# Sixteen graph blocks computed once before the span loop, and the last column sums spread over three engines

### Which function is being tuned?

```python
A = (dist == 1).astype(X.dtype) + jnp.eye(N, dtype=X.dtype)
nrm = jnp.maximum(jnp.sqrt(jnp.sum(X * X, axis=1)), EPS)
sim = X @ X.T / (nrm[:, None] * nrm[None, :])
m = (A + sim) * 0.5
d = jnp.exp(jnp.diagonal(m) - jax.nn.logsumexp(m, axis=1))
out = jax.nn.relu(X * d[:, None])
```

### What does the change do?

The products of blocks sixteen away are made once, for rows 0 to 15, ahead of span 0, in four groups of four blocks (g, g+4, g+8, g+12) into banks 4 to 7, each group as soon as its parts of `HM` and `MH` are turned. ScalarE makes four exponentials of 512 columns, which go straight into blocks 16 to 31 of `colacc` (those are no longer cleared). VectorE sums them along the free dimension into `row16` and adds this to the first 16 row sums behind the loop. Span 1 waits for the last of the four exponentials. The last copy of `HM`, VectorE's, gets a semaphore of its own (`HM_end`).

Behind the loop, blocks 16 to 31 of `colacc` are transposed and summed by ScalarE (16 activations of 128 columns with an accumulated sum), blocks 8 to 15 are transposed and reduced by VectorE (two reductions), and for blocks 0 to 7 TensorE multiplies each block by a column of ones (eight products with one column). x2R's half 1 goes to channels between the transposes, its half 0 once VectorE has read the column products from bank 2.

```diff
@@ -239,7 +239,7 @@
         rsS, simii = small[:, 192:224], small[:, 224:256]
         colsum = small[:, 300:332]
         shift2 = small[:, 376:378]
-        o2, far_out = cut(0, 2048), cut(2048, 2048)
+        o2, summed = cut(0, 2048), cut(2048, 2048)
 
 
         x3S = cut(16384, 2048)
@@ -269,8 +269,6 @@
         def image_rows(b):
 
             return view(x3_bank(b // 4), 64 * (b % 4), [(256, 4), (1, 64)])
-
-        COL_PIECES = (16, 20, 24, 28, 0, 4, 8, 12)
 
         CONV_PAIRS, QUADS = 3, 4
 
@@ -477,7 +475,8 @@
 
             sp.dma_start(x2R, dram(scratch_x2, 0, [(64, P), (8192, 32), (1, 64)])).then_inc(sem("x2R_in"), 16)
 
-            sp.wait_ge(sem("HM"), 4)
+            sp.wait_ge(sem("HM"), 3)
+            sp.wait_ge(sem("HM_end"), 1)
             sp.wait_ge(sem("MH"), 4)
             for t in (HM, MH):
                 sp.dma_start(t[:, 4096:6144], t[:, 0:2048]).then_inc(sem("wrap_in"), 16)
@@ -653,8 +652,8 @@
             pool.wait_ge(sem("masked"), 9)
             fold_rows(7, 8)
             pool.wait_ge(sem("window_done"), 1)
-            pool.memset(colacc[:, 0:REACH * P], 0.0).then_inc(sem("col_near"), 1)
-            pool.memset(colacc[:, REACH * P:NODE_BLOCKS * P], 0.0).then_inc(sem("col_far"), 1)
+            pool.memset(colacc[:, 0:8 * P], 0.0).then_inc(sem("col_near"), 1)
+            pool.memset(colacc[:, 8 * P:REACH * P], 0.0).then_inc(sem("col_far"), 1)
             pool.memset(apad, 0.0).then_inc(sem("apad_zero"), 1)
 
 
@@ -874,11 +873,19 @@
                 act.activation(view(HM, q * P, [(4 * P, 8), (1, P)]), view(turned(q, 0), 0, [(P, 8), (1, P)]),
                                ACT.Copy).then_inc(sem("HM"), 1)
 
+            def far_quarter(g):
+
+                return view(colacc, (REACH + g) * P, [(4 * P, 4), (1, P)])
+
             def span_exp(i, k):
                 act.wait_ge(sem("span_done"), i + 1)
                 act.activation(E[k], ps[:, (k % 2) * 2048:(k % 2 + 1) * 2048], ACT.Exp, scale=0.5 / SPLIT ** 2,
                                accum_out=rowsum[:, bass.ds(i, 1)]).then_inc(sem("exp_done"), 1)
 
+            for g in range(4):
+                act.wait_ge(sem("far_done"), g + 1)
+                act.activation(far_quarter(g), view(bank(4 + g), 0, [(P, 4), (1, P)]), ACT.Exp,
+                               scale=0.5 / SPLIT ** 2).then_inc(sem("far_exp"), 1)
             for i in range(4):
                 span_exp(i, i)
             with act.Fori(1, NODE_BLOCKS // 4) as it:
@@ -886,18 +893,14 @@
                     act.wait_ge(sem("col_near"), 4 * it + k - 2)
                     span_exp(4 * it + k, k)
 
-            for t in range(2):
-                for i in range(REACH):
-                    if t == 0 and i == 0:
-                        act.wait_ge(sem("far_done"), 4)
-                    elif t == 1 and i % 4 == 0:
-                        act.wait_ge(sem("far_done"), 5 + i // 4)
-                    c, row = i * P, REACH * (1 - t) + i
-                    act.activation(far_out[:, c:c + P], ps[:, c:c + P], ACT.Exp, scale=0.5 / SPLIT ** 2,
-                                   accum_out=row16[:, row:row + 1]).then_inc(sem("far_exp"), 1)
-                if t == 0:
-                    act.wait_ge(sem("simii"), 1)
-                    act.activation(dexp, simii, ACT.Exp, scale=0.5 / SPLIT ** 2, bias=half[:, :]).then_inc(sem("dexp"), 1)
+            act.wait_ge(sem("simii"), 1)
+            act.activation(dexp, simii, ACT.Exp, scale=0.5 / SPLIT ** 2, bias=half[:, :]).then_inc(sem("dexp"), 1)
+            for m in range(4):
+                act.wait_ge(sem("col_turned"), m + 1)
+                for i in range(4):
+                    b = 4 * m + i
+                    act.activation(summed[:, b * P:(b + 1) * P], view(bank(2 + m), i * P, [(1, P)]), ACT.Identity,
+                                   accum_out=colsum[:, REACH + b:REACH + b + 1]).then_inc(sem("high_summed"), 1)
             act.wait_ge(sem("table"), 3)
             load_table(ACT.Sqrt)
             root(rstd, pvar)
@@ -1250,9 +1253,13 @@
             low_half(3)
             for q in range(1, 4):
                 keep_turned(MH, q, 1, "MH")
-            keep_turned(HM, 3, 0, "HM")
+            keep_turned(HM, 3, 0, "HM_end")
             link(dve.tensor_tensor(out=simii, in0=n2, in1=rsS, op=ALU.mult))
             dve.tensor_tensor(out=simii, in0=simii, in1=rsS, op=ALU.mult).then_inc(sem("simii"), 1)
+            for g in range(4):
+                dve.wait_ge(sem("far_exp"), g + 1)
+                dve.tensor_reduce(view(row16, g, [(4, 4)]), view(colacc, (REACH + g) * P, [(4 * P, 4), (1, P)]), AX.X,
+                                  ALU.add).then_inc(sem("far_rows"), 1)
 
             def add_span(i, k):
 
@@ -1282,15 +1289,21 @@
             for i in range(REACH + 1, NODE_BLOCKS):
                 add_wrapped(i)
 
-            for m, b in enumerate(COL_PIECES):
-                dve.wait_ge(sem("col_turned"), m + 1)
-                dve.tensor_reduce(colsum[:, b:b + 4], view(bank(4 + m % 4), 0, [(P, 4), (1, P)]), AX.X,
+            dve.wait_ge(sem("exp_done"), NODE_BLOCKS)
+            dve.wait_ge(sem("far_rows"), 4)
+            link(dve.tensor_tensor(out=rowsum[:, 0:REACH], in0=rowsum[:, 0:REACH], in1=row16[:, 0:REACH], op=ALU.add))
+            for m in range(2):
+                b = 8 + 4 * m
+                dve.wait_ge(sem("col_turned"), 5 + m)
+                dve.tensor_reduce(colsum[:, b:b + 4], view(bank(6 + m), 0, [(P, 4), (1, P)]), AX.X,
                                   ALU.add).then_inc(sem("col_summed"), 1)
-            dve.wait_ge(sem("far_exp"), 32)
             dve.wait_ge(sem("dexp"), 1)
-            link(dve.tensor_tensor(out=Ssum, in0=rowsum, in1=row16, op=ALU.add))
-            dve.wait_ge(sem("col_summed"), 8)
-            link(dve.tensor_tensor(out=Ssum, in0=Ssum, in1=colsum, op=ALU.add))
+            dve.wait_ge(sem("col_summed"), 2)
+            dve.wait_ge(sem("high_summed"), REACH)
+            dve.tensor_tensor(out=Ssum[:, 8:32], in0=rowsum[:, 8:32], in1=colsum[:, 8:32], op=ALU.add)
+            dve.wait_ge(sem("low_summed"), 8)
+            dve.tensor_tensor(out=Ssum[:, 0:8], in0=rowsum[:, 0:8], in1=bank(2, 8), op=ALU.add).then_inc(sem("low_read"), 1)
+            dve.wait_ge(sem("low_read"), 1)
             link(dve.reciprocal(Ssum, Ssum))
             dve.tensor_tensor(out=view(Ssum, 0, [(4, 8), (1, 4)]), in0=view(Ssum, 0, [(4, 8), (1, 4)]),
                               in1=view(dexp, 0, [(1, 8), (8, 4)]), op=ALU.mult).then_inc(sem("scale_ready"), 1)
@@ -1581,9 +1594,6 @@
                         ins = pe.transpose(view(turned(q, which), P * j, [(1, P)]),
                                            view(hm, (8 * q + j) * 192 + 64 * which, [(1, P)]), ident16)
                     ins.then_inc(sem("turn_done"), 1)
-            pe.wait_ge(sem("HM"), 4)
-            pe.wait_ge(sem("MH"), 4)
-
             def half_products(dst, i, col, n):
 
                 w = HM[:, i * P:(i + 1) * P]
@@ -1604,8 +1614,21 @@
                         ins = pe.matmul(bank(b0, edges.ap[1][1]), identS, edges, start=False, stop=True)
                 ins.then_inc(sem("span_done"), 1)
 
+            for g in range(4):
+                pe.wait_ge(sem("MH"), g + 1)
+                if g < 3:
+                    pe.wait_ge(sem("HM"), g + 1)
+                else:
+                    pe.wait_ge(sem("HM_end"), 1)
+                for i in range(4):
+                    b = 4 * i + g
+                    ins = half_products(view(bank(4 + g), i * P, [(1, P)]), b, (b + REACH) * P, P)
+                ins.then_inc(sem("far_done"), 1)
+
             even, odd = adj16[:, 0:3 * P], adj16[:, 3 * P:6 * P]
             for k in range(4):
+                if k == 1:
+                    pe.wait_ge(sem("far_exp"), 4)
                 span(k, k, (even, odd)[k % 2])
             pe.wait_ge(sem("wrap_in"), 32)
             with pe.Fori(1, NODE_BLOCKS // 4 - 1) as it:
@@ -1614,38 +1637,12 @@
             for k, edges in enumerate((even, odd, adj_last, adj16[:, 3 * P:4 * P])):
                 span(NODE_BLOCKS - 4 + k, k, edges)
 
-            def far(t, g):
-
-                for i in range(4 * g, 4 * g + 4):
-                    ins = half_products(view(ps, i * P, [(1, P)]), i + REACH * (1 - t), (i + REACH * t) * P, P)
-                ins.then_inc(sem("far_done"), 1)
-
-            def turn_columns(m, spans):
-
-                pe.wait_ge(sem("col_far"), spans + 1)
-                pe.wait_ge(sem("col_near"), spans + 1)
-                if m >= 4:
-                    pe.wait_ge(sem("col_summed"), m - 3)
+            def turn_columns(m, first):
+
                 for i in range(4):
-                    b = COL_PIECES[m] + i
-                    ins = pe.transpose(view(bank(4 + m % 4), i * P, [(1, P)]), colacc[:, b * P:(b + 1) * P], ident)
+                    b = first + i
+                    ins = pe.transpose(view(bank(2 + m), i * P, [(1, P)]), colacc[:, b * P:(b + 1) * P], ident)
```

(39 more changed lines are left out.)

### What does the profiler show before the change?

The page is one execution under the profiler, slowest core; times in us unless marked ns, Lnnn a source line. Parts: engine busy times, 40 slices in busy tenths (PEclk is TensorE's granted clock), DMA queues, the critical chain, the costliest instruction groups (busy, mean ns, idle before and its releaser), DMA issues.

```text
span 309.2 us, 8539 instructions
## 1 busy us (share of the span) xinstructions
PE 275.0 (89%) x3522; PEld 167.1 (54%) x3522; DVE 263.3 (85%) x380; ACT 160.3 (52%) x297; POOL 123.4 (40%) x169
## 2 busy tenths in 40 slices
PE   7797999489799999999799989759999999998993
PEld 7446989227454443466465654644434343347682
DVE  8878999897976599999948876994999999999783
ACT  1396322024250999940000003597899888999440
POOL 8301999973800679999995007000000000000000
PEclk9999999989999999999999999799999999999999
DMA  3512110000000000000000000363000000000004
GB/s 97 157 42 61 30 43 6 2 0 0 3 0 0 0 1 2 4 4 4 5 2 4 4 5 0 136 139 136 1 0 0 0 0 0 0 2 0 2 2 137
DMA packets 6680, 7.99 MB, mean 26 GB/s; under 512 B 2292, under 2 KB 4852, under 8 KB 6644
## 3 DMA queue, kind: packets, MB, share of 16 engines
q1 hardware_dynamic: 6036, 6.73, 7.3%
q10 hardware_dynamic: 608, 0.75, 0.8%
HBM read 4.33 MB, written 2.10 MB: 21 GB/s over the span
## 4 chain that ended last, share of the span: by engine, by line
PE 45%; ACT 13%; DVE 13%; issue 12%; POOL 12%; ACTq 1%; DMA 1%; DVEq 0%; POOLq 0%
PE ps L1344 9%; PE ps L1358 9%; POOL arena L622 9%; PE ps L1601 7%; PE ps L1482 5%; PE ps L1496 5%; PE ps L1379 3%; POOL arena L612 3%; ACT arena L896 3%; ACT arena L879 2%; DVE arena L1280 1%; PE ps L1687 1%; DMA xs<-in_x 1%; ACT arena L688 1%; ACT arena L868 1%
## 5 line engine op out<-in xcount | busy, mean ns | idle before, releaser
L1601 PE MATMUL ps<-arena 128*128 (+1 forms) x256 | 63.4, 380 | 6.2 <-ACT arena L879 4.9
L879 ACT ACTIVATE arena<-ps 128x2048 f32<-128x2048 f32 x32 | 60.1, 1878 | 7.6 <-PE ps L1601 7.6
L1601 PEld LDWEIGHTS ps<-arena 128*128 (+1 forms) x256 | 24.3, 97 | 40.6 <-issue 14.1
L1263 DVE TENSOR_TENSOR arena<-arena 128x1024 f32 (+3 forms) x34 | 36.6, 1151 | 4.0 <-ACT arena L879 4.0
L1164 DVE TENSOR_TENSOR turns<-arena,ps 128x896 f32<-128x896 f32 (+2 forms) x30 | 32.8, 1150 | 6.0 <-PE ps L1496 6.0
L622 POOL TENSOR_TENSOR arena<-arena 128x768 f32<-128x768 f32 x18 | 34.6, 1954 | 2.7 <-ACT arena L782 2.4
L1344 PE MATMUL ps<-turns,k 128*128 128x512 f32 x80 | 34.7, 593 | 0.0
L1358 PE MATMUL ps<-arena 64*64 64x240 f32 (+3 forms) x576 | 30.2, 363 | 4.1 <-issue 2.3
L1280 DVE TENSOR_TENSOR arena<-arena 128x1024 f32<-128x1024 f32 (+13 forms) x30 | 32.2, 1148 | 0.3
L1358 PEld LDWEIGHTS ps<-arena 64*64 64x64 f32 x576 | 27.8, 178 | 7.4 <-issue 4.8
L841 ACT ACTIVATE xs<-ps 128x512 f32<-128x512 f32 x2 | 1.2, 595 | 53.4 <-DVE stats L1188 53.4
(11 more groups left out here) (239 smaller groups left out, 513.4 us busy)
## 6 DMA issues: line engine op xcount, KB each, us to landing
scratch_x<-xs SPq DMA_DIRECT2D x4, 256.0 KB
arena<-arena SPq DMA_DIRECT2D x2, 512.0 KB, 3.2
xs<-in_x SPq DMA_DIRECT2D x8, 64.0 KB
xs<-in_x ACTq DMA_DIRECT2D x8, 64.0 KB
out<-arena SPq DMA_DIRECT2D x2, 256.0 KB, 2.3
arena<-in_toep SPq DMA_DIRECT2D x8, 56.0 KB, 2.0
out<-arena SPq DMA_DIRECT2D x3, 128.0 KB, 2.5
arena<-in_toep SPq DMA_DIRECT2D x1, 320.0 KB, 5.4
```

The source lines that it names most:

```text
L879: act.activation(E[k], ps[:, (k % 2) * 2048:(k % 2 + 1) * 2048], ACT.Exp, scale=0.5 / SPLIT ** 2, accum_out=rowsum[:, bass.ds(i, 1)]).then ...
L1263: dve.tensor_tensor(out=cc, in0=cc, in1=E[k][:, lo * P:hi * P], op=ALU.add).then_inc(sem(name), 1)
L1601: ins = pe.matmul(bank(b0 + q), w, m[:, bass.ds(i * P + 512 * q, 512)], start=(t == 0), stop=(t == 1 and q > 0))
```

### What were the times without the change?

| | before |
|---|---|
| median of 3 runs | 312.88 us (312.36 to 314.15) |
| the profiled execution | 310.97 us |
| its span, first to last instruction | 309.2 us |
| mean granted TensorE clock | 0.989 |
| busy: PE, DVE, ACT, POOL | 275.0, 263.3, 160.3, 123.4 us |

### What happened to the run time?

The edit saved 0.57% of the run time.

The changed kernel takes 310.96 us (median of 11 runs, 309.23 to 312.63) where the kernel before, on the same chip, takes 312.86 (11 runs): a ratio of 0.9943, 95% interval 0.9916 to 0.997. Twelve more executions later gave 310.8 and 0.9945 (0.9918 to 0.9972). The forecast of 310.7 and its range held; three terms of its sum did not, and cancelled but for half a microsecond, which is luck.

The account below looks back on a forecast made before the run. No one engine bounds the whole: VectorE's adds fill the loop, ScalarE's small exponentials the tail. With the later start counted in, the last addition moves from 287.97 to 285.80, saving 2.17: 312.88 - 2.17 = 310.7 us, range 309.6 to 313.0.

Parts of the forecast that it names:

- The far products: Ahead of the loop: the last group of the 32 new half products, 0.44 us, is all they could cost.
- The far exponentials: Ahead of the loop: four 128x512 exponentials at 0.597 each on ScalarE, delaying exponential 0 by 1.07 us, odd spans by 1.46.
- Both chains keep their 4.33: In the loop: even and odd spans still take 4.33 us per two spans, so exponential 31 ends 1.46 later.
- The tail's chain: Behind exponential 31: TensorE's fixed queue of transposes, x2R and column products sets the last addition at 285.80, 2.17 us earlier.
- The column products: In the tail on TensorE: eight products, 16 instructions 0.105 apart, 1.68 us with 0.2 of drain.
- Cover: In the tail: ScalarE's sums and VectorE's reductions end 0.7 and 0.95 us before TensorE's chain; x2R's second product barely covered.
- The signs that were named: Trace signs: right, first exponential about 1.1 us later; wrong, loop above 4.33 a pair or column products ending behind 286.
- The clock falls in the tail: Rival: in the tail the granted clock falls, some 3 us at half pace cost 1.5, giving 312.2; chance 0.10.
- The loop loses its pairing: Rival: in the loop TensorE pauses twice a pair, costing 4.2 us, net +2.0, giving 314.9; chance 0.06.
- The lower bounds: Rival: the new pieces cost their least, ScalarE's 285.1 sets the end, 2.7 us saved, giving 310.2; chance 0.08.
- The upper bounds: Rival: column products at 3.04 leave 0.8 us saved, far exponentials at 1.06 leave 0.3, giving 312.1 to 312.6; chance 0.17.
- Sums reload the table: Rival: in the tail ScalarE reloads its table for 1.28 us, ending at 286.4, gain 1.6, giving 311.3; chance 0.05.

### Why was the prediction right, and where it was not?

- **The far products** were to cost at most 0.44 ahead of span 0. Their last group takes 0.44, until 212.12, and span 0 starts net at 209.16, 0.54 later than before; exponential 0 waits for ScalarE, not for them. Right.
- **The far exponentials** were taken at 0.597, a duration of one standing by itself. Four in a row start 0.48 apart, which is the lower bound (0.47). That is the mis-sized term of the start: exponential 0 +0.62 instead of +1.07, the odd spans +1.03 instead of +1.46. The steps from there (span 1's wait, TensorE's order, the odd spans later than the even by 0.4) held.
- **"Both chains keep their 4.33"** failed. The changed kernel goes at 8.75 for four spans, 4.375 for two; with four copies ahead of ScalarE's code its loop goes at 8.65 and ends 0.50 sooner. The change moved ScalarE's loop in its code, and no row of the kernel before could show a price for that. Exponential 31 starts net at 278.53 instead of 277.00, +1.53, where +1.46 was forecast: 1.03 from the start, 0.50 from the loop. The right sum came from two wrong terms, by luck.
- **The tail's chain** was right link by link, from the handoff of 0.05 to VectorE's last addition. The term that was off is x2R: 1.90 on the queue, not the 1.54 of its weight loads' row. That row (here 1.51 for the same 32) counts the loads alone; the distance to the next product on TensorE is what its queue pays, and the forecast had it as its upper bound, 1.97. With 0.59 instead of 0.48 for the four transposes ahead of it and 1.36 instead of 1.43 for the twelve behind, the tail is 0.40 longer.
- **The column products**: 1.88 from the first to VectorE's addition, 1.68 + 0.2 in the forecast. Right, by the row of 128x128 weights.
- **Cover**: ScalarE's sums (done at 287.82) and VectorE's addition of 24 columns (288.56) lie 1.4 and 0.67 ahead of the last addition. Right, and shown by the kernels with half of the sums and with one product. x2R's second product is covered too, narrowly, as forecast: VectorE's first half of the scaling ends at about 291.25 (290.07 and half of 2.36), and the nodes start on TensorE at 291.35, 2.12 behind VectorE's addition, where it was 2.24 before.
- **The sum**: the last addition came 1.70 earlier instead of 2.17, by -0.44 (start), +0.50 (loop) and +0.40 (tail); the end of the span 1.76 earlier. The median fell by 1.90. That the median came within 0.3 of the forecast is in part luck.
- **The signs that were named.** Two of those for "wrong" came: the loop takes more than 4.33 a pair, and the column products end net at 286.23 (287.35 + 1.84 - 2.96), behind 286. Of those for "right", the last exponential (+1.53), the pace of the column products (1.84) and VectorE's adds without a pause came as said; the first exponential (+0.62, not +1.1) and the nodes on TensorE (net 288.39, 1.82 before 290.21, not 2.2) did not.

The rivals. *The clock falls in the tail*: not in the changed kernel, at 1.00 there. But the mechanism is real: it came in three kernels that reach the tail sooner, at the forecast place and price (1.48 between the narrow and the wide products, forecast 1.5), and took all that they had gained. What was missed is that it stands in the way of the next improvement. *The loop loses its pairing*: no; the loop lost 0.5 in another way, some 0.025 a span, far from the 0.145 from which that decides; and with four copies the spans lost their pairing at no cost. *The lower bounds*: true of the far exponentials alone. *The upper bounds*: true of x2R alone. *Sums reload the table*: no load stands between the exponentials and the sums, and the sums start right behind the diagonal.

The Trainium skill's advice to keep additions on VectorE (ScalarE: Activation LUTs, Rules for kernel authors) was weighed against a free ScalarE. The kernel with the far blocks alone is the advice followed, all 32 sums on VectorE, and its stage is 2.37 longer: the measurement decides against it here, though eight of the sums that left VectorE went to TensorE, so that not all of the 2.37 is ScalarE's. The prediction's first rival drew on the Trainium skill's statement that transposes do not count as activity (TensorE: Matmul & The Clock Gate, Part 4: PE-mode transpose). The traces do not bear it out: in the changed kernel's tail the clock did not fall; where it fell, in other kernels, other products with the same transposes took the fall away; and with twelve copies the clock, at 0.50 from 201.3 on, rose to 1.00 at 208.1, with nothing but transposes on TensorE from 202.41 until then.

### What carries over to other kernels?

Price an instruction in a queue by the distance to the next one in a row of the same kind, not by its own duration or by its weight loads' row; two of the three wrong terms were mis-sized for want of that. When work is moved off a path, ask which engine's clock, queue or buffer the shorter path then meets: here VectorE's adds and TensorE's clock took back most of the later gains. And leave room for a loop whose code has merely moved: here 0.10 us for each pass of four spans, 0.50 for the loop.

### What did the runs show of the hardware that was not expected?

- A loop of ScalarE whose code lies four instructions further on takes 0.10 less for each pass of four spans (8.65 instead of 8.75); written out it takes 8.59, and 8.37 with TensorE's loop written out too.
- Sixteen instructions of TensorE, each with new 128x128 f32 weights, take 1.84 to 1.92 with one moving column and 2.02 with 128; behind the narrow ones the granted clock fell to 0.50 in three traces and stayed at 1.00 in seven, behind the wide ones it stayed at 1.00 in the one trace.
- Exponentials of 128x512 start 0.48 apart in a row, where another function's 128x512 lasts 0.597 on average by itself; sums of 128x128 with an accumulator start 0.25 apart.
